# Two row tiles at once: spreading the sampling positions with pairs of 54-row matmuls

## The chip, the cores and the metric

One Trainium2 chip, all 8 cores. Each core computes one image of the batch by itself, with the same program; no data goes between cores. The metric is the device time of one execution, in microseconds, on the slowest core. The engines are called PE (matrix engine), DVE (vector), ACT (scalar, activations), POOL (general) and SP (issues transfers).

## What is computed

A block of a vision network on an image of 56 x 56 x 64: a layer norm, a deformable convolution (DCNv3) with 16 groups of 4 channels and 9 points, an MLP, then one attention layer and a mixture of 8 experts on the 3136 tokens. What matters here is the sampling of the deformable convolution, cut to its core:

```python
x1 = depthwise_conv(layer_norm(x))
off = x1 @ off_w.T + off_b                 # (H, W, 16 groups, 9 points, 2)
m = softmax(x1 @ mask_w.T + mask_b)        # over the 9 points
px, py = grid + off                        # a position in the padded image
sampled = bilinear(img, px, py)            # zero outside, 4 channels a group
out = (sampled * m).sum(points)
```

## The kernel before

Bilinear sampling is done without a gather. For each group g and point p, a hat function max(0, 1 - |px - column|) gives the weight of each column of the image, and the same in y the weight of each row. The image's 56 columns times two halves of rows stand on 112 partitions. A matmul of the column weights `hx` (112 x tokens) with the table `tab` of the group's image (112 x 116, that is 29 rows of 4 channels) gives for 128 tokens the values of each row, and DVE multiplies these by the row weights `hy` and adds them up.

**Blocks, groups, tiles.** The tokens are cut into 7 blocks, of 3, 4, 4, 4, 4, 3 and 3 tiles (`BLOCK_TILES`): tiles of 128 tokens where a block has three, 124 where it has four, so that a block has 384 or 496 tokens. The sampling stage runs over blocks t, over the 16 groups g, over tiles l. `tile` (L491) on PE issues nine fp32 products, one per point, into one of two buffers `t_ps`; the trace records each fp32 matmul as two. DVE reduces the tile (L840, four reductions), and waits in each direction are counted by `s_t` and `s_tf`.

**How the weights get onto 112 partitions.** The position px of one group and point is one value per token, and it must stand on all 112 partitions. That is done by a matmul with a selection matrix, `broadcast` (L477): px is kept as three fp16 parts (whole, fraction, rest) in `xfr`; a chunk of 36 rows of each part is copied by SP into `stk`, three copies per chunk (`load_chunk`, L375), so that 3 x 36 = 108 partitions stand above each other. `sel` has for each of the 36 rows a matrix of 108 x 112 with three ones (the third scaled by `FRAC`). One fp16 matmul of 108 rows, 112 columns of weights and 496 (or 384) moving columns adds the three parts and spreads them. There is one such matmul per group and point, 1008 in all, made two groups ahead (`ahead`).

**The ring.** These matmuls write into a ring of two PSUM banks, `ring[:, n % 2]`, with n the place in one list, `sequence`. ACT reads each entry (`dx_abs`, L601) as |px - column| into `ab`; later DVE makes `hx` of it, three points at a time (`x_weights`, L784). `s_fill` counts the entries filled and `s_free` those read:

```python
def fill(n):
    wait(pe, s_free, n - 1)
```

So entry n waits until entry n - 2, which stood in the same bank, has been read. Into the ring go, too, the position matmuls (four per block) and the token matmuls (one per tile) that prepare the next block (`at_half`). On PE a ring matmul stands after every third product of the last three tiles of a group (`p % 3 == 2 and share(t, l) >= 0`); ACT takes the entries in the same order, three in the first half of a group and six in the second, behind its own two passes over `dy` (L595, L599). Ahead of the first tile PE spreads the first two groups, 18 matmuls in a row.

After the sampling stage comes the token stage (MLP, attention, experts) with its helper for matmuls in L1121; the change doesn't touch it.

Of the kernel before, what the change touches and what calls it, by code (L numbers as in the profile page):

```python
# [56 lines left out]
NCH = GP // CH  # L57
YC = RY * CG
# [34 lines left out]
def const_tables():  # L93

    sel = np.zeros((3, CH, CH, KH), np.float16)
    for j in range(CH):
        sel[0, j, j] = 1.0
        sel[1, j, j] = 1.0
        sel[2, j, j] = FRAC
# [15 lines left out]
        "c_sel": sel.reshape(3 * CH, CH * KH),  # L115
# [84 lines left out]
def conv_stage(nc, d, samp_dram, sem, tokens_in):  # L200
    with ExitStack() as ctx:
# [7 lines left out]
        sel = sb("sel", [3 * CH, CH, KH], F16)  # L209
# [21 lines left out]
        stk = sb("stk", [3 * CH, NCH, TB], F16)  # L231
# [61 lines left out]
        CONSTS = 16 * 11  # L293
        LNS, PXS, MSS = 7, 10, 4
# [38 lines left out]

        before = [*early_order, *(("px", g, p) for g in (-2, -1) for p in range(P))]
        sequence = [(None, *x) for x in before]
        for t in range(NBLK):
            for h in range(2 * G):
                if ahead(t, h // 2) < GROUPS:
                    sequence += [(t, "px", h // 2, p) for p in (range(3, P) if h % 2 else range(3))]
                if h in at_half(t):  # L340
                    sequence.append((t, *at_half(t)[h]))
# [21 lines left out]
        def _(sp):  # L363
# [11 lines left out]
            def load_chunk(pb, c, bc_before):  # L375

                if c == 0:
                    wait(sp, s_xfr, pb + 1)
                elif bc_before is not None:
                    wait(sp, s_fill, bc_before)  # L380
                rows, half = (c % 2) * CH, c // 2
                for k in range(3):
                    sp.dma_start(stk[k * CH:(k + 1) * CH, c, :],
                                 xfr[rows:rows + CH, k, half * TB:(half + 1) * TB]).then_inc(s_stk[c], 16)
# [35 lines left out]
            for c in range(NCH):  # L420
                sp.wait_ge(s_stk[c], 48 * NBLK)

        @block.tensor
        def _(pe):
# [52 lines left out]
            def broadcast(t, g, p):  # L477

                j = (g + 2) % G * P + p
                if j % CH == 0:  # L480

                    if t is None:
                        pe.wait_ge(s_stk[0], 48)
                    else:
                        pe.wait_ge(s_stk[j // CH], t * 48 + (48 if g + 2 < G else 96))
                fill(use(t, "px", g, p))
                n = block_tokens(ahead(t, g) // G)
                nc.tensor.matmul(bank(t, "px", g, p)[0:KH, 0:n], sel[:, j % CH, :], stk[:, j // CH, 0:n],  # L488
                                 start=True, stop=True).then_inc(s_fill, 1)

            def tile(t, g, l):  # L491
# [3 lines left out]
                for p in range(P):  # L495
                    if l == 0 and p % 3 == 0:
                        pe.wait_ge(s_hx, 3 * (t * G + g) + p // 3 + 1)
                    first = p * TB + l * m
                    i = nc.tensor.matmul(t_ps[0:m, n % 2, p, 0:YC], hx[:, g % 2, first:first + m], tab[:, g * YC:(g + 1) * YC],  # L499
                                         start=True, stop=True)  # L500
                    if p == P - 1:
                        i.then_inc(s_t, 1)
                    if ahead(t, g) < GROUPS and p % 3 == 2 and share(t, l) >= 0:
                        broadcast(t, g, 3 * share(t, l) + p // 3)
# [12 lines left out]
            for g in (-2, -1):  # L517
                for p in range(P):
                    broadcast(None, g, p)
# [16 lines left out]
        def _(act):  # L536
# [95 lines left out]
            for t in range(NBLK):  # L632
                for g in range(G):
                    for part in range(2):
# [6 lines left out]
                        if ahead(t, g) < GROUPS:  # L641
                            dx_abs(t, g, range(3, P) if part else range(3))
# [11 lines left out]
        def _(dve):  # L654
# [62 lines left out]
            def positions(pb, t, part):  # L717
# [21 lines left out]
                elif part == 5:  # L739
# [3 lines left out]
                    for c in range(NCH):  # L743
                        wait(dve, s_stk[c], pb * 48)
# [951 lines left out]
```

## Time and profile before

| | us |
|---|---|
| median of 3 runs (1715.4 to 1715.75) | 1715.46 |
| the profiled execution | 1715.23 |
| its span on the slowest core | 1713.4 |
| PE busy in the span | 1580.0 (92%) |
| DVE | 1294.0 (76%) |
| ACT | 1067.2 (62%) |
| POOL | 759.2 (44%) |

The span runs from the first to the last instruction of a core; the execution's own time is some 2 us longer. A row of the timeline gives start, length, engine, line, operation, output and inputs, and how many records were merged into it ("x6"); in brackets stands the time that the engine was idle before, and what ended it. A matmul's end is modelled, so rows of one engine overlap. PEld stands for the weight loads of PE.

### The profile page before, as it was taken

How to read it: one execution, taken by the hardware profiler on the slowest of the kernel's cores; microseconds unless marked ns; L12 is line 12 of the kernel's file. 1: busy time of each engine (PE TensorE's matmuls, PEld its weight loads, DVE VectorE, ACT ScalarE, POOL GpSimd, SP SyncE). 2: the span in 40 equal slices, each digit the busy share in tenths (PEclk: the TensorE clock that was granted, in tenths of full speed). 3: DMA queues.
4: the chain of work that ended last, by engine and by line, in shares of the span. 5: the costliest groups of instructions: out<-in, count | busy, mean ns of one | idle time of the engine just before them, and what ended most of it. 6: DMA issues, size and time to landing. Idle time of an engine off the chain costs nothing. (4 is left out here: it accounts for less than half of the span.)

```text
span 1713.4 us, 29029 instructions; the slowest of 8 cores (1711.0 to 1713.4 us)
## 1 busy us (share of the span) xinstructions
PE 1580.0 (92%) x10433; PEld 1261.1 (74%) x10433; DVE 1294.0 (76%) x4224; ACT 1067.2 (62%) x1626; POOL 759.2 (44%) x859
## 2 busy tenths in 40 slices
PE   4899899999999999999999999968869997999998
PEld 2688888989899889998999999955643332455556
DVE  6699989998999899989999999953227887332222
ACT  2677777778777878887877788822127774322221
POOL 3789777876885454445544444431012331000000
PEclk9999999999999999999999999975559998555555
DMA  1100000000000000000000000010000000000000
GB/s 46 35 1 4 9 4 1 9 4 4 2 9 5 7 1 9 10 2 1 9 10 1 9 9 2 1 24 1 1 0 1 1 1 1 0 3 3 3 4 7
DMA packets 22813, 10.85 MB, mean 6 GB/s; under 512 B 18752, under 2 KB 22362, under 8 KB 22663
## 3 DMA queue, kind: packets, MB, share of 16 engines
q1 hardware_dynamic: 22668, 8.98, 2.1%
q8 instruction: 83, 1.36, 0.3%
q14 instruction: 62, 0.51, 0.1%
HBM read 4.37 MB, written 1.61 MB: 3 GB/s over the span
## 5 line engine op out<-in xcount | busy, mean ns | idle before, releaser
L499 PEld LDWEIGHTS t_ps<-tab,hx 112*124 112x124 f32 (+1 forms) x7200 | 929.9, 190 | 85.6 <-DVE acc L840 60.2
L499 PE MATMUL t_ps<-tab,hx 112*124 112x116 f32 (+1 forms) x7200 | 952.7, 273 | 37.7 <-DVE acc L840 36.1
L610 ACT ACTIVATE ab<-ring,hat_bias 112x496 f32<-112x496 f32 (+1 forms) x1008 | 629.5, 634 | 213.3 <-PE ring L488 209.9
L840 DVE CUSTOM_DVE_ANT_0 t_ps<-t_ps,hy 124x261 f32<-124x261 f32 (+1 forms) x1600 | 635.2, 457 | 62.0 <-PE t_ps L499 61.7
L488 PE MATMUL ring<-stk,sel 108*112 108x496 f16 (+1 forms) x1008 | 361.0, 359 | 6.2 <-ACT ab L610 3.4
L794 DVE TENSOR_SCALAR hx<-ab 112x1488 f32<-112x1488 f32 (+1 forms) x336 | 330.4, 983 | 9.7 <-POOL hy L902 7.2
L881 POOL TENSOR_TENSOR dy<-iota_y,py 128x522 f32<-128x522 f32 x224 | 224.2, 1001 | 237.9 <-DVE hx L794 237.8
L902 POOL TENSOR_TENSOR hy<-dy,mask 128x522 f32<-128x522 f32 x224 | 212.8, 971 | 169.1 <-DVE hx L794 161.6
L840 DVE DVE_READ_ACCUMULATOR2_ANT acc<- 124x1 f32 (+1 forms) x1600 | 221.7, 139 | 0.0
L488 PEld LDWEIGHTS ring<-stk,sel 108*112 108x112 f16 x1008 | 133.8, 133 | 12.6 <-ACT ab L610 9.6
L1609 POOL TENSOR_TENSOR stat<-stat,half_power 128x4 f32<-128x4 f32 (+1 forms) x21 | 19.8, 944 | 274.3 <-DVE stat L1427 274.3
L1306 ACT ACTIVATE he<-fc_c,w_1b 128x512 f32<-128x512 f32 (+1 forms) x56 | 35.8, 641 | 159.1 <-PE fc_c L1121 158.4
L1545 DVE TENSOR_TENSOR prod<-moe_ps,g_w 128x512 f32<-128x512 f32 x25 | 17.3, 692 | 150.0 <-PE moe_ps L1121 150.0
L1306 ACT ACTIVATE e<-s_ps 128x1024 f32<-128x1024 f32 x98 | 95.0, 1021 | 44.0 <-PE s_ps L1121 44.0
L1121 PEld LDWEIGHTS moe_ps<-w,he 128*128 128x128 f32 x400 | 87.2, 330 | 37.6 <-issue 37.6
L599 ACT ACTIVATE dy<-dy 128x1044 f32<-128x1044 f32 (+1 forms) x112 | 109.4, 977 | 2.1
L595 ACT ACTIVATE dy<-dy 128x1044 f32<-128x1044 f32 (+1 forms) x112 | 108.8, 972 | 0.0
L1620 POOL TENSOR_TENSOR qd<-zq,slot 128x512 f32<-128x512 f32 x49 | 49.6, 1043 | 113.0 <-DVE zq L1474 113.0
L930 POOL TENSOR_TENSOR x<-x,tap_product 64x224 f32<-64x224 f32 x96 | 93.4, 973 | 7.5
L1121 PE MATMUL fc_c<-nt_c,w 64*128 64x512 f32 (+1 forms) x112 | 94.8, 1003 | 0.0
L1121 PE MATMUL moe_ps<-w,he 128*128 128x64 f32 x400 | 91.9, 424 | 0.0
L1121 PE MATMUL s_ps<-qd,kst 32*128 32x512 f32 x392 | 76.2, 673 | 14.2 <-POOL qd L1620 13.0
(160 smaller groups left out, 1227.8 us busy)
## 6 DMA issues: line engine op xcount, KB each, us to landing
stk<-xfr SPq DMA_DIRECT2D x84, 34.9 KB
sel<-in_c_sel_dram SPq DMA_DIRECT2D x1, 850.5 KB
x_in<-in_x_dram SPq DMA_DIRECT2D x6, 128.0 KB, 3.0
s_in<-samp_dram SPq DMA_DIRECT2D x6, 128.0 KB, 3.1
out_dram<-o_sb SPq DMA_DIRECT2D x6, 128.0 KB, 2.0
w<-in_w_dram SPq DMA_DIRECT2D x2, 256.0 KB
samp_dram<-samp SPq DMA_DIRECT2D x4, 124.0 KB
x_in<-in_x_dram SPq DMA_DIRECT2D x2, 224.0 KB, 5.2
```

Of the source, the lines that this page charges most:

```text
L488: nc.tensor.matmul(bank(t, "px", g, p)[0:KH, 0:n], sel[:, j % CH, :], stk[:, j // CH, 0:n], start=True, stop=True).then_inc(s_fill, 1)
L499: i = nc.tensor.matmul(t_ps[0:m, n % 2, p, 0:YC], hx[:, g % 2, first:first + m], tab[:, g * YC:(g + 1) * YC], start=True, stop=True)
L595: nc.scalar.activation(dy_of(u), dy_of(u), ACT.Abs).then_inc(s_da, 1)
L599: nc.scalar.activation(dy_of(u), dy_of(u), ACT.Relu, scale=-1.0, bias=1.0).then_inc(s_dr, 1)
L610: nc.scalar.activation(ab[:, v % 2, p, 0:n], bank(t, "px", g, p)[0:KH, 0:n], ACT.Abs, bias=hat_bias[:, 0:1]).then_inc(s_free, 1)
L794: V.tensor_scalar(hx[:, (g + 1) % 2].rearrange("q (p n) -> q p n", n=TB)[:, points, 0:n], ab[:, (ahead(t, g) - 1) % 2, points, 0:n], 1.0, ...
L840: i = V.tensor_tensor_reduce(out=tv, in0=tv, in1=hy[0:m, g % 2, l], scale=1.0, scalar=0.0, op0=ALU.mult, op1=ALU.add, accum_out=acc[0:m, g ...
L881: i = Q.tensor_tensor(dy_of(u)[:, at], iota_y[0:LT, :].unsqueeze(1).unsqueeze(1).to_broadcast([LT, n, P, RY]), of_block(py, u)[:, at], ALU ...
L902: i = Q.tensor_tensor(hy[:, u % 2, at], dy_of(u)[:, at], of_block(mask, u)[:, at], ALU.mult)
L930: Q.tensor_tensor(dst, dst, over_tokens(vec[:, 2:3]) if k == 0 else product, ALU.add).then_inc(s_tap, 1)
L1121: return nc.tensor.matmul(dst, lhs, rhs, start=start, stop=stop, **kw)
L1306: return nc.scalar.activation(dst, src, f, **kw)
```

## The change

The 108 rows become two stacks of 54 = 3 x 18 rows: rows of even number on partitions 0 to 53, rows of odd number on partitions 64 to 117. Each ring matmul then uses 54 rows, that is a half of the array of 64 rows, alternating between the halves. Two of them are issued back to back, into the two banks of the ring, behind one wait for both. A group's nine points become four pairs and one single, placed by `BROADCAST_AT`; ACT takes four entries in the first half of a group and five in the second.

```diff
+KT, CT = 64, CH // 2
...
-    sel = np.zeros((3, CH, CH, KH), np.float16)
-    for j in range(CH):
-        sel[0, j, j] = 1.0
-        sel[1, j, j] = 1.0
-        sel[2, j, j] = FRAC
+    sel = np.zeros((2, KT, CT, KH), np.float16)
+    for j in range(CT):
+        sel[:, j, j] = 1.0
+        sel[:, CT + j, j] = 1.0
+        sel[:, 2 * CT + j, j] = FRAC
...
-        stk = sb("stk", [3 * CH, NCH, TB], F16)
+        stk = sb("stk", [2 * KT, NCH, TB], F16)
...
+        STK = 96
...
+        BROADCAST_AT = {(0, 2): (0, 1), (0, 7): (2, 3), (1, 3): (4, 5), (1, 8): (6, 7), (2, 4): (8,)}
...
-                    sequence += [(t, "px", h // 2, p) for p in (range(3, P) if h % 2 else range(3))]
+                    sequence += [(t, "px", h // 2, p) for p in (range(4, P) if h % 2 else range(4))]
...
-                for k in range(3):
-                    sp.dma_start(stk[k * CH:(k + 1) * CH, c, :],
-                                 xfr[rows:rows + CH, k, half * TB:(half + 1) * TB]).then_inc(s_stk[c], 16)
+                for side in range(2):
+                    for k in range(3):
+                        first = side * KT + k * CT
+                        sp.dma_start(stk[first:first + CT, c, :],
+                                     xfr[rows + side:rows + CH:2, k, half * TB:(half + 1) * TB]).then_inc(s_stk[c], 16)
...
-            def broadcast(t, g, p):
-
-                j = (g + 2) % G * P + p
-                if j % CH == 0:
...
-                fill(use(t, "px", g, p))
+            def broadcast(t, g, points):
+
+                for p in points:
+                    j = (g + 2) % G * P + p
+                    if j % CH == 0:
...
+                fill(use(t, "px", g, points[-1]))
                 n = block_tokens(ahead(t, g) // G)
-                nc.tensor.matmul(bank(t, "px", g, p)[0:KH, 0:n], sel[:, j % CH, :], stk[:, j // CH, 0:n],
-                                 start=True, stop=True).then_inc(s_fill, 1)
+                for p in points:
+                    j = (g + 2) % G * P + p
+                    rows = slice(j % 2 * KT, j % 2 * KT + 3 * CT)
+                    nc.tensor.matmul(bank(t, "px", g, p)[0:KH, 0:n], sel[rows, j % CH // 2, :], stk[rows, j // CH, 0:n],
+                                     start=True, stop=True).then_inc(s_fill, 1)
...
-                    if ahead(t, g) < GROUPS and p % 3 == 2 and share(t, l) >= 0:
-                        broadcast(t, g, 3 * share(t, l) + p // 3)
+                    if ahead(t, g) < GROUPS and (share(t, l), p) in BROADCAST_AT:
+                        broadcast(t, g, BROADCAST_AT[share(t, l), p])
...
             for g in (-2, -1):
-                for p in range(P):
-                    broadcast(None, g, p)
+                for points in BROADCAST_AT.values():
+                    broadcast(None, g, points)
...
-                            dx_abs(t, g, range(3, P) if part else range(3))
+                            dx_abs(t, g, range(4, P) if part else range(4))
```

On PE, in a four-tile group, from the second tile on; before (`t_ps` rows are the products, `ring` rows the spreading matmuls, `ring_read` is the wait for ACT, `t_free` that for DVE):

```order
L499 MATMUL t_ps<-tab,hx 124x116 [waits t_free]
L499 MATMUL t_ps<-tab,hx 124x116 x2
L488 MATMUL ring<-stk,sel 112x496 [waits ring_read]
L499 MATMUL t_ps<-tab,hx 124x116 x3
L488 MATMUL ring<-stk,sel 112x496 [waits ring_read]
L499 MATMUL t_ps<-tab,hx 124x116 x3
L488 MATMUL ring<-stk,sel 112x496 [waits ring_read]
L499 MATMUL t_ps<-tab,hx 124x116 [waits t_free]
L499 MATMUL t_ps<-tab,hx 124x116 x2
L488 MATMUL ring<-stk,sel 112x496 [waits ring_read]
L499 MATMUL t_ps<-tab,hx 124x116 x3
L488 MATMUL ring<-stk,sel 112x496 [waits ring_read]
```

and with the change:

```order
L509 MATMUL t_ps<-tab,hx 124x116 [waits t_free]
L509 MATMUL t_ps<-tab,hx 124x116 x2
L498 MATMUL ring<-stk,sel 112x496 [waits ring_read]
L498 MATMUL ring<-stk,sel 112x496
L509 MATMUL t_ps<-tab,hx 124x116 x5
L498 MATMUL ring<-stk,sel 112x496 [waits ring_read]
L498 MATMUL ring<-stk,sel 112x496
L509 MATMUL t_ps<-tab,hx 124x116
L509 MATMUL t_ps<-tab,hx 124x116 [waits t_free]
L509 MATMUL t_ps<-tab,hx 124x116 x3
L498 MATMUL ring<-stk,sel 112x496 [waits ring_read]
L498 MATMUL ring<-stk,sel 112x496
```

Where one ring matmul followed every three products, two now follow every five, the second without a wait of its own, and the wait of the first is for the last entry of the pair, so for both banks.

On SP, in the start, the copies into `stk` ahead of the first tile; before:

```order
L373 DMA z<-in_c_z_row_dram 1x3248
L373 DMA x<-in_c_aug_dram 4x3136
L383 DMA stk<-xfr 36x496 [waits xfr_ready]
L383 DMA stk<-xfr 36x496 x11
L389 DMA w_out<-in_w_out_dram 65x64
```

and with the change:

```order
L377 DMA z<-in_c_z_row_dram 1x3248
L377 DMA x<-in_c_aug_dram 4x3136
L389 DMA stk<-xfr 18x496 [waits xfr_ready]
L389 DMA stk<-xfr 18x496 x23
L395 DMA w_out<-in_w_out_dram 65x64
```

A chunk takes six copies of 18 rows where it took three of 36, in all 24 for 12; the weights of the later stages are issued behind them.

## Rows read from the trace of the kernel before

**Rows 1.** The page's first line: span and number of instructions.

```profile
span 1713.4 us, 29029 instructions; the slowest of 8 cores (1711.0 to 1713.4 us)
```

**Rows 2.** Windows, four-tile blocks: stretch, its length, busy PE, weight loads, DVE, ACT, POOL; clock, DMA.

```profile
218.00:887.00 669.00, 648.38 (x5256) 606.94 (x5253) 616.99 (x2310) 530.75 (x754) 409.12 (x436) 1.00 0.02 5
```

**Rows 3.** Waits, 80 to 1120 us: who waits, for whom: us in total, times, longest.

```profile
ACT ab L610 <- PE ring L488: 203.7, 758, 1.7
...
PEld t_ps L499 <- DVE acc L840: 58.8, 72, 1.6
```

**Rows 4.** Timeline of PE in a four-tile group: start, us, instruction, [idle before].

```profile
550.98 0.38 PE L488 MATMUL ring<-stk,sel 108*112 108x496 f16 x1
...
554.64 0.37 PE L488 MATMUL ring<-stk,sel 108*112 108x496 f16 x1
554.85 0.81 PE L499 MATMUL t_ps<-tab,hx 112*124 112x116 f32 x6
555.49 0.38 PE L488 MATMUL ring<-stk,sel 108*112 108x496 f16 x1
...
560.62 0.38 PE L488 MATMUL ring<-stk,sel 108*112 108x496 f16 x1
```

**Rows 5.** Timeline of PE in the last block, three tiles a group.

```profile
1030.53 0.33 PE L488 MATMUL ring<-stk,sel 108*112 108x384 f16 x1
...
1038.00 0.33 PE L488 MATMUL ring<-stk,sel 108*112 108x384 f16 x1
```

**Rows 6.** Timeline of SP, 100 to 1140 us: the store of each block's samples.

```profile
217.69 0.37 SPq L410 DMA_DIRECT2D samp_dram<-samp  x1
...
886.64 0.26 SPq L410 DMA_DIRECT2D samp_dram<-samp  x1
...
1019.58 0.38 SPq L410 DMA_DIRECT2D samp_dram<-samp  x1
```

**Rows 7.** Timeline of PE's weight loads (PEld) in the same four-tile group.

```profile
554.54 0.13 PEld L488 LDWEIGHTS ring<-stk,sel 108*112 108x112 f16 x1
```

**Rows 8.** Timeline of PE in the attention stage.

```profile
1395.55 0.66 PE L1121 MATMUL mix_ps<-nd,ident 128*64 128x128 f32 x8
1396.14 1.14 PE L1121 MATMUL s_ps<-qd,kst 32*128 32x512 f32 x8
...
1398.73 1.70 PE L1121 MATMUL s_ps<-qd,kst 32*128 32x512 f32 x8 [0.46 <-POOL qd L1620]
1400.36 0.38 PE L1121 MATMUL kq_ps<-w_qkv,nt 65*128 65x128 f32 x1
```

**Rows 9.** Timeline of the weight loads there.

```profile
1400.36 0.41 PEld L1121 LDWEIGHTS kq_ps<-w_qkv,nt 65*128 65x128 f32 x3 [0.76 <-issue]
```

**Rows 10.** Timeline of PE: three products behind a wait for DVE.

```profile
504.94 0.91 PE L499 MATMUL t_ps<-tab,hx 112*124 112x116 f32 x6
```

**Rows 11.** Timeline of ACT in two four-tile groups: its reads of the ring.

```profile
534.57 1.22 ACT L610 ACTIVATE ab<-ring,hat_bias 112x496 f32<-112x496 f32 x2
...
555.05 0.68 ACT L610 ACTIVATE ab<-ring,hat_bias 112x496 f32<-112x496 f32 x1 [0.18 <-PE ring L488]
```

**Rows 12.** Timeline of ACT ahead of the first tile.

```profile
59.30 1.05 ACT L610 ACTIVATE ab<-ring,hat_bias 112x384 f32<-112x384 f32 x2 [0.19 <-PE ring L488]
60.54 0.58 ACT L610 ACTIVATE ab<-ring,hat_bias 112x384 f32<-112x384 f32 x1 [0.19 <-PE ring L488]
```

**Rows 13.** Timeline of PE in the start, three places.

```profile
15.90 0.64 PE L436 MATMUL ring<-ident,x_in 112*64 112x112 f32 x2 [15.90 <-DMA x<-in_c_aug_dram]
...
54.98 0.89 PE L488 MATMUL ring<-stk,sel 108*112 108x384 f16 x2 [2.75 <-DMA stk<-xfr]
...
61.18 0.57 PE L488 MATMUL ring<-stk,sel 108*112 108x384 f16 x1 [0.20 <-ACT ab L610]
```

**Rows 14.** Timeline of DVE in the start.

```profile
20.92 0.50 DVE L699 TENSOR_SCALAR x<-xpad,dw_taps,vec 64x448 f32<-64x448 f32 x1 [3.54 <-ACT xpad L552]
```

**Rows 15.** Timeline of SP's queue: the first chunk loads.

```profile
51.18 9.21 SPq L383 DMA_DIRECT2D stk<-xfr  x12
```

More of the change, by code:

```diff
@@ L114, in const_tables @@
         "c_slot": slot.reshape(TP, 16),
-        "c_sel": sel.reshape(3 * CH, CH * KH),
+        "c_sel": sel.reshape(2 * KT, CT * KH),
         "c_hat_bias": hat_bias,
@@ L208, in conv_stage @@
         ident = tokens_in.ident
-        sel = sb("sel", [3 * CH, CH, KH], F16)
+        sel = sb("sel", [2 * KT, CT, KH], F16)
         hat_bias = sb("hat_bias", [KH, 1])
@@ L420, in _ @@
             for c in range(NCH):
-                sp.wait_ge(s_stk[c], 48 * NBLK)
+                sp.wait_ge(s_stk[c], STK * NBLK)
         @block.tensor
@@ L475, in tokens @@
                 i.then_inc(s_fill, 1)
-            def broadcast(t, g, p):
-                j = (g + 2) % G * P + p
-                if j % CH == 0:
[L482 to L485, printed above, removed]
-                fill(use(t, "px", g, p))
-                n = block_tokens(ahead(t, g) // G)
-                nc.tensor.matmul(bank(t, "px", g, p)[0:KH, 0:n], sel[:, j % CH, :], stk[:, j // CH, 0:n],
-                                 start=True, stop=True).then_inc(s_fill, 1)
+            def broadcast(t, g, points):
+                for p in points:
+                    j = (g + 2) % G * P + p
+                    if j % CH == 0:
+                        if t is None:
+                            pe.wait_ge(s_stk[0], STK)
+                        else:
+                            pe.wait_ge(s_stk[j // CH], t * STK + (STK if g + 2 < G else 2 * STK))
+                fill(use(t, "px", g, points[-1]))
+                n = block_tokens(ahead(t, g) // G)
+                for p in points:
[3 more added lines that the diff above has]
+                                     start=True, stop=True).then_inc(s_fill, 1)
             def tile(t, g, l):
@@ L743, in positions @@
                     for c in range(NCH):
-                        wait(dve, s_stk[c], pb * 48)
+                        wait(dve, s_stk[c], pb * STK)
                     dve.wait_ge(s_pc, s + 7)
```

## The prediction

> **What bounds the kernel now.** I read the cores first, then the busy time of the engines by stage, then the waits, then single groups of the sampling stage on the timeline. All eight cores end within 2.4 us of each other [rows 1], so one tells the story; its profiled execution took 1715.2 us, against a median of 1715.46 us of the runs. The change touches the sampling stage and the start before it, nothing of the token stage. In the four blocks of four tiles TensorE (PE) is busy for 648.4 of 669 us, DVE for 617.0, ACT for 530.8, and the granted clock is 1.00 [rows 2]. When PE stops in this stage it is for DVE (58.8 us on its weight loads, in 72 waits); a wait of PE for ACT to read a ring bank is not among the long ones, while ACT waits 203.7 us for PE to fill one [rows 3]. So PE sets the pace, DVE is some 5% behind it, and the ring has slack.
>
> The stage repeats one pattern. A four-tile group that waits for nothing lasts from one last ring matmul to the next, 550.98 to 560.62: 9.64 us, for nine ring matmuls and 36 table products (each is two records, so "x6" is three). Three products take 0.64 us (554.85 to 555.49), 0.213 each; a ring matmul adds 0.21 [rows 4]. In three-tile groups nine ring matmuls come every 7.47 us [rows 5]; with 384 columns for 496 one is good for some 0.165, so that 27 products have 0.22 each. The four blocks of four tiles took 669.0 us from store to store, 167.2 each, the sixth block 132.9 [rows 6].
>
> **What a pair costs.** Today weights are loaded ahead: the ring matmul of 554.64 has its load at 554.54 [rows 4, 7]. All matmuls of this stage use the full array; the new ring matmuls take half of its rows, and PE must go over to half-array tiles and back, five times a group. No switch between 64 and 128 rows stands in this stage, but the attention stage switches all the time [rows 8]: scores on row tiles of 32 begin at 1396.14, where the matmuls of 64 columns before them end at 1396.21 by the record; full-array matmuls begin at 1400.36, where the scores before them end at 1400.43. Both start 0.07 us ahead of the recorded end. Without a switch it is 0.16: the ring matmul ends at 555.01, the product starts at 554.85 [rows 4]. So a switch delays the start by 0.09. And the load behind it is not ahead: that of 1400.36 starts with its own matmul, after 0.76 us without a load [rows 9]. A product whose load is not ahead costs 0.10 more: the three behind a stop take 0.91 us, others 0.81 [rows 4, 10]. For the ring's own load I take 0.05, the middle of 0 and 0.10, as it brings 112 columns of fp16 where a product's brings 124 of fp32. In sum 0.09 + 0.05 before and 0.09 + 0.10 behind: **0.33 us for each block of ring matmuls**, between 0 (a switch between 64 and 128 rows might be free) and 0.5; I take the value of the switches that stand there. The Trainium skill has a rule that speaks against the change: changing the tiling mode drains TensorE (TensorEngine Tiling (Array Packing), Key Properties); by that rule there are ten drains a group, and the starts at 1396.14 and 1400.36 agree, with the unhidden load on top.
>
> Do the two of a pair share one stream? The eight score records of 1396.14, 512 columns each on four row tiles, take 1.14 us [rows 8]; one after another at the ring's own rate (0.21 for 496 columns) they would need 1.7 or more. I take it that they do. A pair then costs 0.21 + 0.33 = 0.54 instead of 0.42, the single 0.54 instead of 0.21: a four-tile group grows by 4 x 0.12 + 0.33 = 0.81 us, a three-tile group by 4 x (0.495 - 0.33) + 0.33 = 0.99.
>
> **The wait for both banks.** A pair may start only when ACT has read both entries before it. From the start of a ring matmul to ACT's read is 0.41 (554.64 to 555.05), two reads in a row take 1.22 [rows 4, 11], and from the end of a read to the released matmul it is 0.06 (60.54 + 0.58 to 61.18) [rows 12, 13]; with the load that is 0.41 + 0.05 + 1.22 + 0.06 = 1.74 us from pair to pair. PE's own way is 0.54 + 5 x 0.213 = 1.61. It waits 0.13, three times a group, 0.39; the single needs one read only and waits for nothing, and the first pair has 16 products ahead of it. In three-tile groups two reads take 1.05 [rows 12], the loop at most 0.41 + 0.05 + 1.05 + 0.06 = 1.57, against 0.495 + 5 x 0.22 = 1.60: no wait.
>
> A plain four-tile group is thus 9.64 + 0.81 + 0.39 = 10.84, a three-tile one 7.47 + 0.99 = 8.46.
>
> **The sum.** Sixteen plain groups of four tiles make 154.2 of the 167.2 us of a block; the other 13.0 are the next block's position and token matmuls and the waits for DVE. DVE is busy for 617.0 / 4 = 154.2 us of a block, less than the 173.4 of sixteen new groups, so its waits go; the other matmuls stay, and each now stands beside a ring that is emptied in pairs. I take 7.5 of the 13.0, between 0 and 13: 180.9, **+13.7 a block, +55 for four**. The sixth block: 16 x 8.46 + 6 = 141.4, +8.5 on 132.9. The first block is like it, but starts slowly for other reasons: +5, between 0 and 13. The last block spreads in 14 of its groups: +14.
>
> **The start.** Three small terms. The selection constant shrinks from 108 x 4032 to 128 x 2016 values of 2 bytes, 871 to 516 KB; PE's first matmul waits for the last constant until 15.90, and DVE stands 3.54 us before its first tap at 20.92 [rows 13, 14]: a gain between 0 and 3.5, I take 1.7. The chunk that the first ring matmul waits for (54.98, released by the transfer) now takes six issues instead of three, at 9.21 / 12 = 0.77 each [rows 13, 15]: +2.3 if an issue costs the same with half the rows, 0 if it goes by rows; I take 2.3, as the row gives a price per issue alone. The 18 ring matmuls ahead of the first tile come two per 1.24 us; in pairs a round is a matmul of 0.57, two reads of 1.05 and 0.06, 1.68: six rounds, 0.44 more each, +2.6 [rows 12, 13]. Net +3.2. Later chunks take twice the issues, some 18 us of a block's 167, four groups ahead of their use: nothing. ACT's reads keep their number and order, split four and five: nothing, while its 79% leave room; if they didn't, the loop of 1.74 would be longer.
>
> In sum 55 + 8.5 + 5 + 14 + 3.2 = 86: 1715.2 + 86 = **1801 us**.
>
> **Rivals.** *Switches of 64 and 128 rows are free.* Then a pair is one stream, 0.21, and saves 0.84 a group, but the loop of 1.69 stands against 0.21 + 1.07 = 1.28: three waits of 0.41 take 1.23 back. +0.39 over 64 groups is 25 us, part of it where PE waits for DVE now; three-tile groups come out about even (3 x 0.25 against 4 x 0.165). With the start: 1715 to 1745, about 1730. The rows of two kinds of switch speak against it. The Trainium skill puts the speedup at up to 2x for a contraction of 64 rows or fewer (TensorEngine Tiling (Array Packing), Theoretical Speedup); by that rule alone this is the case. Chance 0.06.
>
> *The halves don't run together.* The second matmul of a pair adds its stream: 0.84, less the 0.39 of ring waits that it covers, on 64 groups 29 us; 4 x 0.165 on 46 three-tile groups 30: 1860. The change would then not do what it says. The 1.14 us of eight score records speaks against it; fp16 and 64-row tiles stand in no row. Chance 0.06.
>
> *Faster: PE gets out of DVE's way.* If a pair cost one stream and ACT gave both banks back within 1.28 us, DVE would be the bound: 154.2 for 167.2 in four blocks, 52 us less, 1715.2 - 52 + 3.2 = 1666. It decides where the loop of 1.74 falls under 1.28; two reads alone take 1.22. Chance 0.03.
>
> **How the numbers follow.** The forecast has 0.82, the rest (a lower granted clock once PE stands more often, for one) 0.03. A measurement of this kernel can tell 0.2%, 3.4 us, from no change. Faster by more: 0.04, the third rival and a corner of the others; within: 0.02, the low end of the first; slower: 0.94. Around 1801 the ring's unhidden load is good for 5 x 0.05 us on 110 groups, some 20 either way with the ring wait behind it, the 7.5 of the blocks for 30, the start for 4. They won't all go one way: 1760 to 1845, which leaves out most of the three rivals, 0.15, and little else.
>
> **What would show it.** Right: the stretch of the four-tile blocks grows to about 724 us, plain groups to 10.8, those of the last block to 8.5; loads start with their matmul on both sides of each pair; the two of a pair start together; PE waits for ACT's reads, some 64 x 0.39 = 25 us in sum; its waits for DVE nearly go; the clock stays at 1.00. Wrong: products that follow a pair by 0.21 with their load ahead (free switches), a second half that starts 0.2 after the first, DVE busy over 95%, or a clock below 1.00 in this stage.

## The result: 1914 us, and where the time went

The changed kernel takes **1914.44 us** (median of 4 runs, 1912.3 to 1915.01) against 1715.61 of the kernel before on the same chip: a ratio of 1.116 (95% interval 1.1135 to 1.1179). One of the four executions of the kernel before, at 1760.29 us, fell into the chip's slower state; it counts in that median, but not in the ratio. The kernel is slower, as forecast, but by 199 us and not by 86: the time lies outside the range of 1760 to 1845.

The cores come first. Before, all eight ended within 2.4 us [rows 1]. With the change (span and mean granted clock of each core of the profiled execution):

```profile
core 2: 1913.1 us, clock 0.889
...
core 5: 1809.8 us, clock 0.884
core 6: 1840.4 us, clock 0.885
core 7: 1884.1 us, clock 0.889
```

The same program on equal amounts of work ends 103 us apart; in the four runs the early cores change places, and the slowest always ends at 1910 to 1913. Core 5, at 1809.8, is close to the forecast of 1801. So most of the miss is something that core 5 was spared. The stores of each block's samples (timeline of SP, slowest core) say where, beside [rows 6]:

```profile
333.30 0.38 SPq L416 DMA_DIRECT2D samp_dram<-samp  x1
...
1064.11 0.25 SPq L416 DMA_DIRECT2D samp_dram<-samp  x1
...
1206.04 0.39 SPq L416 DMA_DIRECT2D samp_dram<-samp  x1
1335.52 0.36 SPq L416 DMA_DIRECT2D samp_dram<-samp  x1
```

and on core 5 the first one:

```profile
234.35 0.38 SPq L416 DMA_DIRECT2D samp_dram<-samp  x1
```

| stretch | before | after, core 2 | more | forecast |
|---|---|---|---|---|
| up to the first block's store | 217.69 | 333.30 | **+115.6** | +8.2 (start 3.2, block 5) |
| four blocks of four tiles | 668.95 | 730.81 | +61.9 | +55 |
| sixth block | 132.94 | 141.93 | +9.0 | +8.5 |
| last block (its store before: 1135.48) | 115.90 | 129.48 | +13.6 | +14 |
| the rest of the span | 577.9 | 577.6 | -0.3 | 0 |

Everything but the first block came as forecast, within 7 us. Inside a four-tile group (timeline of PE, slowest core), beside [rows 4]:

```profile
602.30 0.42 PE L498 MATMUL ring<-stk,sel 54*112 54x496 f16 x2
602.65 1.34 PE L509 MATMUL t_ps<-tab,hx 112*124 112x116 f32 x10
604.05 0.42 PE L498 MATMUL ring<-stk,sel 54*112 54x496 f16 x2
604.39 1.34 PE L509 MATMUL t_ps<-tab,hx 112*124 112x116 f32 x10
605.66 0.41 PE L498 MATMUL ring<-stk,sel 54*112 54x496 f16 x1
606.00 3.77 PE L509 MATMUL t_ps<-tab,hx 112*124 112x116 f32 x32
609.71 0.42 PE L498 MATMUL ring<-stk,sel 54*112 54x496 f16 x2
```

The two of a pair are one row of 0.42 us, as long as the single at 605.66 (0.41): they do run together. Behind each ring block (a pair or the single) the next product starts 0.34 to 0.35 later, where a ring matmul took 0.21 before. The single, which doesn't wait, comes 1.61 us after the pair before it (604.05 to 605.66), a pair that waits for both banks 1.75 (602.30 to 604.05): the forecast had 1.61 and 1.74. The weight loads (PEld, same core) start with their matmuls, where before they went 0.10 ahead [rows 4, 7]:

```profile
602.30 0.13 PEld L498 LDWEIGHTS ring<-stk,sel 54*112 54x112 f16 x2
602.65 1.16 PEld L509 LDWEIGHTS t_ps<-tab,hx 112*124 112x124 f32 x10 [0.22 <-issue]
```

The waits of these four blocks (333 to 1064 us; us in total, times, longest):

```profile
PEld t_ps L509 <- issue: 77.2, 350, 0.3
PEld ring L498 <- ACT ab L620: 35.4, 148, 0.2
PEld t_ps L509 <- DVE acc L850: 9.0, 22, 0.7
```

The first row is the product's load that now starts only behind the ring block, 0.22 us of standstill each; the second the wait for both banks; the third, the wait for DVE, has shrunk to 9.0 us (the same four blocks had 33.9 in 41 waits before, the whole stage 58.8 [rows 3]).

**The first block** is different. Its beginning on the slowest core, and the place on core 5 where things change (both timelines of PE):

```profile
71.04 1.63 PE L509 MATMUL t_ps<-tab,hx 112*128 112x116 f32 x6 [0.67 <-ACT ab L620]
72.60 0.57 PE L498 MATMUL ring<-stk,sel 54*112 54x384 f16 x2
73.10 2.48 PE L509 MATMUL t_ps<-tab,hx 112*128 112x116 f32 x10
```

```profile
84.34 3.33 PE L509 MATMUL t_ps<-tab,hx 112*128 112x116 f32 x14
87.60 0.57 PE L498 MATMUL ring<-stk,sel 54*112 54x384 f16 x2
88.10 1.37 PE L509 MATMUL t_ps<-tab,hx 112*128 112x116 f32 x10
```

The same five products take 2.48 us at 73.10 and 1.37 at 88.10, the pair 0.57 ahead of it and (in later rows) 0.37. TensorE runs at the lower of its two levels, 1.2 GHz, up to 88.1 us on core 5, and at 2.4 GHz from there on. On core 2 that comes only here:

```profile
327.39 5.76 PE L509 MATMUL t_ps<-tab,hx 112*128 112x116 f32 x32
333.08 0.42 PE L498 MATMUL ring<-stk,sel 54*112 54x496 f16 x2
```

It is the border of the first two blocks, where 16 products stand in a row without a ring block. The rise on core 5 falls right behind the seven products of 84.34, the longest row inside the first block, which comes once in a group, where two groups meet; the rises at 156.5, 268.1 and 284.6 us on three more cores fall behind such a row too, which on the same cores had come several times before without a rise. The trace's record of the clock begins with the rise, at 71.3 to 74.3 us on the eight cores of the kernel before, and after the change at 88.1 (core 5), 156.5 (core 6), 268.1 (core 7), 284.6 (core 3) and, on the other four cores, 330.1 to 333.2. The windows don't show it: they put the clock at 1.00 in both stretches, for want of a record.

```profile
71.00:333.30 262.30, 262.20 (x1058) 212.95 (x1058) 131.78 (x455) 109.41 (x191) 102.08 (x155) 1.00 0.02 6
333.30:1064.10 730.80, 711.11 (x5284) 580.31 (x5282) 617.23 (x2315) 508.04 (x758) 387.52 (x436) 1.00 0.02 5
```

The first row counts PE as busy for all of its 262 us, with DVE (131.78) and ACT (109.41) half idle: it is the length of a matmul that shows the level, not the busy share or the clock column.

### The profile page after: what moved, and what is told of

It is laid out like the page before. It is cut to its first block and busy times, and to the rows that moved or that the text cites. A ratio compares the mean times of both kernels' runs of the same rounds, so it can differ in the third digit from the quotient of the medians.

```text
span 1913.1 us, 29113 instructions; the slowest of 8 cores (1809.8 to 1913.1 us)
## 1 busy us (share of the span) xinstructions
PE 1789.2 (94%) x10433; PEld 1306.0 (68%) x10433; DVE 1284.0 (67%) x4224; ACT 1036.3 (54%) x1626; POOL 713.0 (37%) x859
## 3 DMA queue, kind: packets, MB, share of 16 engines
HBM read 4.02 MB, written 1.61 MB: 3 GB/s over the span
## 5 line engine op out<-in xcount | busy, mean ns | idle before, releaser
L509 PE MATMUL t_ps<-tab,hx 112*124 112x116 f32 (+1 forms) x7200 | 1043.7, 299 | 6.1 <-DVE acc L850 3.9
L620 ACT ACTIVATE ab<-ring,hat_bias 112x496 f32<-112x496 f32 (+1 forms) x1008 | 590.6, 632 | 415.4 <-PE ring L498 415.2
L804 DVE TENSOR_SCALAR hx<-ab 112x1488 f32<-112x1488 f32 (+1 forms) x336 | 315.6, 939 | 8.6 <-ACT ab L620 8.6
L498 PE MATMUL ring<-stk,sel 54*112 54x496 f16 (+1 forms) x1008 | 239.9, 426 | 23.1 <-ACT ab L620 9.7
L498 PEld LDWEIGHTS ring<-stk,sel 54*112 54x112 f16 x1008 | 74.0, 129 | 106.0 <-ACT ab L620 48.9
L940 POOL TENSOR_TENSOR x<-x,tap_product 64x224 f32<-64x224 f32 x96 | 66.4, 692 | 7.5
```

Source lines behind the costliest of these rows:

```text
L498: nc.tensor.matmul(bank(t, "px", g, p)[0:KH, 0:n], sel[rows, j % CH // 2, :], stk[rows, j // CH, 0:n], start=True, stop=True).then_inc(s_f ...
L620: nc.scalar.activation(ab[:, v % 2, p, 0:n], bank(t, "px", g, p)[0:KH, 0:n], ACT.Abs, bias=hat_bias[:, 0:1]).then_inc(s_free, 1)
L804: V.tensor_scalar(hx[:, (g + 1) % 2].rearrange("q (p n) -> q p n", n=TB)[:, points, 0:n], ab[:, (ahead(t, g) - 1) % 2, points, 0:n], 1.0, ...
L940: Q.tensor_tensor(dst, dst, over_tokens(vec[:, 2:3]) if k == 0 else product, ALU.add).then_inc(s_tap, 1)
```

## The experiments

**Theory A:** the sampling stage behaves as forecast; what was missed is the level of TensorE's clock in the first block. It starts at 1.2 GHz and is kept there by the breaks that the ring blocks make in PE's stream, until a longer run of products without one happens to come. **Rivals:** the pairs or the waits for ACT hold the clock down as such (B); it rises and falls again (C); the half-array matmuls do it, not the breaks (A2); and on the other term, the loss of the later blocks: the wait for both banks costs nothing and all of it is the change of array size (D), or the change of array size is cheap and the loss comes from the ring's waits (E, F).

### A longer run of products at the start: two ways

The first moves ring blocks in one group of 112:

```diff
+        FIRST_AT = {(1, 3): (0, 1), (1, 8): (2, 3), (2, 2): (4, 5), (2, 6): (6, 7), (2, 8): (8,)}
...
+            return FIRST_AT if (t, g) == (0, 0) else BROADCAST_AT
```

> The changed kernel, but in the very first group of the sampling stage the five ring blocks stand behind its products 13, 18, 21, 25 and 27 in place of 3, 8, 13, 18 and 23, so that PE begins the stage with 13 products in a row. Nothing else differs. Theory A (it is the breaks by ring blocks that held the granted clock at 1.2 GHz through the first block; where PE once has a longer unbroken run of products it goes to 2.4 GHz and stays there): the rise comes on all cores within some 10 us of the first product, at 75 to 80 us, the first block takes about 145 us from its first product, and the time is near 1810 us (1800 to 1822), that is 0.945 of the changed kernel, and near what the one core took that rose at 88.1 us (span 1809.8). Rival B (the pairs or the waits for ACT as such keep the clock low at the start, wherever they stand): nothing moves, 1910 to 1920. Rival C (it rises, but falls back with the blocks of the second group): between, with two stretches of 421 ns products in the profile.

Measured: 1913.11 us (ratio 1.1154, 1.1138 to 1.1169), no gain; yet six cores of the profiled execution ended at 1802 to 1807, and two, 6 and 7, at 1911. On those six the clock rose at 74.0 to 77.3 us, on the two at 333. The beginning on core 1 and on core 6:

```profile
70.74 4.88 PE L515 MATMUL t_ps<-tab,hx 112*128 112x116 f32 x26 [0.67 <-ACT ab L626]
75.55 0.37 PE L504 MATMUL ring<-stk,sel 54*112 54x384 f16 x2
```

```profile
70.78 5.90 PE L515 MATMUL t_ps<-tab,hx 112*128 112x116 f32 x26 [0.67 <-ACT ab L626]
76.61 0.57 PE L504 MATMUL ring<-stk,sel 54*112 54x384 f16 x2
```

The same 13 products took 4.88 us on core 1, where the rise fell into them, and 5.90 on core 6, where it did not. The expectation of 1810 missed, since the metric is the slowest core and the rise was expected on all; rivals B and C are at odds with the six cores all the same. The other three runs had two or three such late cores each, in all 10 of 32. A run of 13 products brings the rise on most cores, not on all; why not on the others is not settled.

The second puts 16 products, whose results are overwritten, ahead of the first tile:

```diff
+                    pe.wait_ge(s_tf, 1)
+                    pe.wait_ge(s_hx, 3)
+                    for k in range(16):
+                        nc.tensor.matmul(t_ps[0:LT, 0, k % P, 0:YC], hx[:, 0, k % P * TB:k % P * TB + LT], tab[:, 0:YC],
+                                         start=True, stop=True)
```

> The changed kernel with 16 more products ahead of the first tile; they write the bank of that tile, which the tile's own products overwrite, so the result stays as it was. Theory A: an unbroken run of some 7 us of products stands at the start, the granted clock rises to 2.4 GHz in or right behind it on all cores (by about 80 us), and the time is that of the experiment with the moved first blocks plus what the 16 products take, 4 to 7 us: about 1815 us (1805 to 1828). Rival B: 1914 + 7 = about 1920 us, with the rise where it was, at 270 to 335 us on most cores.

Measured: **1810.89 us** (1810.74 to 1811.33; ratio 1.0558, 1.0543 to 1.0573), rises at 74.1 to 76.9 us on all eight cores, spans 1805.1 to 1809.0. In the timeline of PE the five products between two pairs are back at 1.37:

```profile
70.69 6.26 PE L537 MATMUL t_ps<-tab,hx 112*128 112x116 f32 x32 [0.67 <-ACT ab L625]
...
79.45 1.37 PE L509 MATMUL t_ps<-tab,hx 112*128 112x116 f32 x10
```

Theory A holds: 16 more products make the kernel 103.6 us faster. The clock in the first block is worth 104 of the 199 us, the mechanics of the change the other 95, in which the 16 products' own 6.1 us stand (70.69 to 76.79). The first block's store comes at 232.56, 14.9 us later than before the change; without the 6.1 that is 8.8, where the forecast had 8.2.

### What keeps the clock down: half arrays, or breaks?

First the pairs at the same places, but on the full array, without any change of array size:

```diff
-                    rows = slice(j % 2 * KT, j % 2 * KT + 3 * CT)
+                    rows = slice(0, KT + 3 * CT)
```

(with `sel` of 118 rows, zeros in the other stack, and `stk` set to zero at the start).

> The changed kernel with the same pairs at the same places and the same order of the ring, but each ring matmul takes all rows 0 to 117 of the array (the selection matrix has zeros for the other stack, the unused rows are set to zero at the start): two matmuls one after the other in place of two at once, and no change between half and full array. Theory A (the half-array matmuls break PE's stream; waits for ACT alone don't hold the clock): rise at 71 to 78 us on all cores, as before the change, and no switch cost: the pair costs its two streams, 0.42 us, and what is left of the loss is the ring's wait for two banks, on four-tile groups 3 waits of about 0.25 us: 1745 to 1780, about 1757 us. Rival B (pairs and their waits hold the clock down): the first block stays at the low level, 1850 to 1870. Rival D (nearly all the loss of the other blocks is the switch, the wait for both banks costs nothing): 1718 to 1735.

Measured: **1759.21 us** (ratio 1.0258, 1.0243 to 1.0272), rises at 75.6 to 79.5 us, the four-tile blocks at 697.2 us: theory A, to 2 us. Pairs and waits for ACT don't hold the clock. The same number prices pairs without half arrays: 44 us over the kernel before, 28 of them in the four-tile blocks (697.2 for 669.0), that is 0.44 a group, so rival D is out. The wait for both banks is longer here than in the changed kernel, as the second of a pair comes one stream later.

Then this kernel with stops added in the first block only: PE waits for the end of its own last product ahead of a ring block, and for the end of the ring block behind it.

```diff
+                        if t == 0 and p == P - 1:
+                            pe.wait_ge(s_t, n + 1)
+                        elif t == 0:
+                            i.then_inc(s_brk, 1)
+                            count[0] += 1
+                            pe.wait_ge(s_brk, count[0])
                         broadcast(t, g, points)
+                        if t == 0:
+                            pe.wait_ge(s_fill, use(t, "px", g, points[-1]) + 1)
```

> The kernel with pairs on the full array, and in the first block alone PE is made to wait for the end of its last product ahead of each ring block, and for the end of the ring block ahead of the next product. So each place that has a change between half and full array in the changed kernel has a stop of about the same length, some 0.2 to 0.4 us, with no half-array matmul anywhere. Theory A1 (the stops in the stream hold the granted clock at 1.2 GHz): the rise comes late, behind 150 us on most cores, and the first block takes 245 us or more in place of 155: 1840 to 1900 us. Rival A2 (it is the half-array matmuls as such, not the stops): the rise comes by 90 us on all cores, as without the stops, and the time is 1759 plus 80 blocks of matmuls by two stops of some 0.3 us: 1795 to 1815.

Measured: 1912.33 us (ratio 1.1149, 1.1133 to 1.1164), with not one half-array matmul; rises at 355.1 us on one core and 373.8 to 376.4 on seven, the first block's store at 376.03. This is the side of A1, and more than its 1840 to 1900: the first block took 303 us from its first product (72.92), 58 more than the 245 with which the range began. Stops alone are enough to hold the clock. But these are longer than the ones in the changed kernel, so each half was run alone: the stop ahead of the ring block,

> Half of the experiment with stops: pairs on the full array, and in the first block PE waits for the end of its last product ahead of each ring block, but not for the end of the ring block behind it: one stop for each ring block in place of two, about as much standstill in sum, some 0.4 us for each, as the two changes of array size have in the changed kernel, 0.5 us at the lower level. If stops of this share are enough by themselves, with no half-array matmul: a late rise as in the changed kernel, on most cores behind 150 us, and a time of 1830 to 1890 us. If the half-array matmuls have their own part in it: the rise comes by about 95 us on all cores, and the time is 1759 plus 80 stops of some 0.2 us, 1770 to 1785.

and the stop behind it:

> The other half: in the first block PE waits for the end of the ring block ahead of the next product, but not for the product ahead of the ring block; some 0.3 us of standstill for each ring block, less than in the changed kernel. As above: a late rise and 1820 to 1880 us if stops alone are enough even at this share; a rise by about 95 us and 1768 to 1785 us if not.

Measured: 1767.58 us (ratio 1.0307, 1.029 to 1.0325), rises at 75.1 to 83.4, for the first; 1831.44 us (1825.61 to 1836.43; ratio 1.0675, 1.0645 to 1.0705), rises at 91.3 on one core and 145.9 to 229.3 on the others, for the second. How long these stops really were is read from the distance of two ring blocks at the lower level, in the timelines of PE. On the full array without stops:

```profile
72.84 0.85 PE L498 MATMUL ring<-stk,sel 118*112 118x384 f16 x2
...
75.60 0.85 PE L498 MATMUL ring<-stk,sel 118*112 118x384 f16 x2
```

with the stop ahead of the block,

```profile
73.83 0.89 PE L499 MATMUL ring<-stk,sel 118*112 118x384 f16 x2
...
76.89 0.89 PE L499 MATMUL ring<-stk,sel 118*112 118x384 f16 x2
```

with the stop behind it,

```profile
77.19 0.85 PE L498 MATMUL ring<-stk,sel 118*112 118x384 f16 x2
...
80.38 0.85 PE L498 MATMUL ring<-stk,sel 118*112 118x384 f16 x2
```

and with both:

```profile
78.10 0.89 PE L499 MATMUL ring<-stk,sel 118*112 118x384 f16 x2
...
81.59 0.89 PE L499 MATMUL ring<-stk,sel 118*112 118x384 f16 x2
```

Five products and a pair take 2.76 us without stops. In the changed kernel they take 2.91 (72.60 to 75.51), in which the pair streams once instead of twice; a second stream is 0.32 at this level (0.85 for two, 0.53 for the single at 86.73 of the kernel with the stop behind). So its standstill is 2.91 - (2.76 - 0.32) = 0.47 a block. In order:

| kernel | standstill per ring block in the first block, us | rise, us |
|---|---|---|
| pairs on the full array | 0 | 75.6 to 79.5 |
| and a stop ahead | 0.30 | 75.1 to 83.4 |
| and a stop behind | 0.43 | 91.3 to 229.3 |
| the changed kernel | 0.47 | 88.1 to 333.2 |
| full array, both stops | 0.73 | 355.1 to 376.4 |

The expectations named 0.4 for the stop ahead and 0.3 for the one behind; it was the other way round. So the early rise with the stop ahead, which by its expectation's words would speak for A2, came at a smaller standstill than it had assumed, and is no case for A2; the stop behind, at nearly the changed kernel's standstill, gave the late rise without half arrays. The changed kernel falls in its place in the order by its standstill alone: no part of the half-array matmuls as such is needed. That they have none was not tried, as half-array matmuls without a change of array size would need other neighbours; nor was the shorter stream of a pair, one for two, tried by itself.

### What one change of array size costs

The single of each group on the full array, pairs as in the change:

```diff
-                    rows = slice(j % 2 * KT, j % 2 * KT + 3 * CT)
+                    rows = slice(j % 2 * KT, j % 2 * KT + 3 * CT) if len(points) == 2 else slice(0, KT + 3 * CT)
```

> The changed kernel with its four pairs on half arrays, but the single of each group on the full array (zeros for the other stack), so that 8 of 10 changes of array size are left in a group, and the longest run without one grows to some 12 products where two three-tile groups meet. Theory A with the forecast's price of 0.33 us a block: 110 x 0.33 = 36 us less in all at 2.4 GHz, 1809.8 - 36 = about 1774 us (1762 to 1790), with a rise of the clock at one of the first borders of groups on all cores, at about 80 to 100 us. Rival B (the clock is held down as before): 1914 - 36 - some 5 more for the low level in the first block = about 1873. Rival E (a change of array size is cheap, the price is in the ring's waits): within 5 us of the changed kernel, or of 1810 if the clock rises.

Measured: 1795.33 us (1782.58 to 1798.04; ratio 1.0452, 1.0419 to 1.0486). Seven cores ended at 1777.0 to 1780.7, with rises at 85.8 to 89.7 us in or right behind the run of 12 products where two groups meet; core 5, where it came at 121.0, at 1792.0. So the clock part of theory A holds on most cores, and the slowest one set the time, 5 us above the expectation's 1790; in the run of 1782.58 us all eight cores ended at 1777.5 to 1780.8. The price is read from a group (timeline of PE):

```profile
506.71 1.34 PE L509 MATMUL t_ps<-tab,hx 112*124 112x116 f32 x10
507.88 0.37 PE L498 MATMUL ring<-stk,sel 118*112 118x496 f16 x1
508.09 3.68 PE L509 MATMUL t_ps<-tab,hx 112*124 112x116 f32 x32
511.70 0.42 PE L498 MATMUL ring<-stk,sel 54*112 54x496 f16 x2
```

Five products up to the single take 1.17 us instead of 1.27, the single 0.21 instead of 0.34, the 16 products behind it 3.61 instead of 3.71 (rows of 604.39 to 609.71 above): 0.10 + 0.13 + 0.10 = 0.33 us for one block's way in and out. The four-tile blocks say much the same: 706.1 us (247.77 to 953.84 by their stores) for 730.8 on core 2 of the changed kernel and 726.8 on its core 5 (234.35 to 961.10), 0.39 and 0.32 for each of 64 groups. Rivals B and E are out.

The other direction is to have more of them: nine single ring matmuls on half arrays, at the old places, with the 16 products at the start.

```diff
-        BROADCAST_AT = {(0, 2): (0, 1), (0, 7): (2, 3), (1, 3): (4, 5), (1, 8): (6, 7), (2, 4): (8,)}
+        BROADCAST_AT = {(s, q): (3 * s + q // 3,) for s in range(3) for q in (2, 5, 8)}
```

> The changed kernel with the 16 extra products ahead of the first tile, and its nine half-array ring matmuls one by one, behind every third product as before the change: 18 changes between half and full array in a group in place of 10, no pair and no wait for two banks. If a ring block on half the array costs its stream and 0.33 us, whatever is in it: four-tile groups 9.64 + 9 x 0.33 = 12.6 us, three-tile groups 10.4, in all 1811 + 64 x 1.7 + 46 x 1.9 = about 2005 us, up to 2030 with 0.35. Rival F (what the pairs lost is the wait for two banks and the later places, a change of array size is cheap): near the kernel before and its start, 1720 to 1800. If the granted clock, once risen, also falls again where the longest run of products is three: 2100 or more.

Measured: 1976.18 us (ratio 1.1521, 1.1505 to 1.1536). One ring matmul and three products, twice:

```profile
624.93 0.41 PE L498 MATMUL ring<-stk,sel 54*112 54x496 f16 x1
625.28 0.91 PE L509 MATMUL t_ps<-tab,hx 112*124 112x116 f32 x6
626.11 0.41 PE L498 MATMUL ring<-stk,sel 54*112 54x496 f16 x1
```

1.18 us from one to the next, 0.85 before the change (0.21 + 0.64 [rows 4]): 0.33 again, with no pair and no wait for two banks. Rival F is out. The sum of 2005 was some 30 us too high. The plain four-tile group, 12.55 (622.58 to 635.13), is within 0.05 of the expected 12.6; but against the kernel with the 16 products alone the four blocks grew by 91.5 us (818.5 for 727.0) and not by 64 x 1.7 = 109, so what lies beside the plain groups must have shrunk, and the first block by 19.5 (its store at 252.06 for 232.56) and not by 16 x 1.9 = 30. In spite of 18 changes a group, and blocks of three-tile groups in which no more than three products stand in a row, the clock rose at 71.2 to 73.9 us and stayed at 1.00 to the end of the sampling stage (1395.6 or later): once up, the breaks didn't bring it down.

### The two terms of the start

New stacks and transfers alone, with the ring matmuls one by one at their old places and over all rows of both stacks (so that `sel` grows to 128 x 4032 values, with zeros for the other stack):

```diff
-                for k in range(3):
-                    sp.dma_start(stk[k * CH:(k + 1) * CH, c, :],
...
+                for side in range(2):
+                    for k in range(3):
+                        first = side * KT + k * CT
+                        sp.dma_start(stk[first:first + CT, c, :],
```

> The kernel before, with nothing but the new stacks: two of 54 rows at partitions 0 and 64 and six transfers per chunk in place of three. The ring matmuls stand where they stood, one by one, on rows 0 to 117 of the array. If the layout costs only what was forecast for the start (three more issues of 0.77 us ahead of the first chunk, and a selection matrix that is larger, not smaller): before + 2 to 4 us, 1717.5 to 1720. Rival (the twelve further issues a block come in SP's way, or stores and chunks are late for the ring): a block grows too, 1725 or more, with PE waiting for a chunk on the slowest core.

Measured: 1717.23 us (ratio 1.0011, 1.0002 to 1.002), 1.7 us above the kernel before and just under the 2 to 4 expected. The first ring matmul comes 2.6 us later than before [rows 13]:

```profile
57.58 0.89 PE L498 MATMUL ring<-stk,sel 118*112 118x384 f16 x2 [4.85 <-DMA stk<-xfr]
```

and the four-tile blocks stay at 668.9 us: the further transfers cost their issues at the start and nothing later. Of the 2.6 us, 0.5 stand in PE's first matmul already (16.40 for 15.90 [rows 13]), behind a larger constant, which leaves 2.1 for three more issues. The 24 issues ahead of the first tile take 17.91 us (timeline of SP), 0.75 each, where 12 of twice the rows took 0.77 each [rows 15].

And the kernel before, its selection constant loaded last and waited for only by the first ring matmul:

```diff
+            sp.dma_start(sel[:].rearrange("k j r -> k (j r)"), d["c_sel"]).then_inc(s_sel, 16)
...
+                        pe.wait_ge(s_sel, 16)
```

> The kernel before, with the selection constant (871 KB) issued last of the constants and waited for only by the first ring matmul, so that PE and DVE start on the other ten. This is the forecast's term for the smaller constant taken alone: between 0 and 3.5 us less, 1712 to 1715.5, about 1713.5. Rival (the start is set by the image's own loading or by ACT behind it): no change, 1715.4.

Measured: 1713.81 us (median of 11 runs) against 1715.54; ratio 0.999 (0.9981 to 0.9999). PE's first matmul starts at 14.69 instead of 15.90 [rows 13], and the first store comes 1.3 us earlier; about 1713.5 had been expected. It is the only version here that is ahead of both kernels, by 0.1%, which is less than what one measurement of this kernel can tell.

## Why the prediction was wrong

- **The step that failed** is the first block's "+5, between 0 and 13". It was sized "like [the sixth block]", which runs at 2.4 GHz, and so took for granted that the clock rises at the start as it did before the change. With the start it measured 115.6, 107 more than forecast; the kernel with 16 more products shows that 104 of the miss are the clock. The text did name "a clock below 1.00 in this stage" as what would make it wrong, but within a rest of 0.03 and with no price. The rows to ask were there. Before the change the first product starts at 68.24 and the clock rises at 71.3 to 74.3 on every core, in a stream in which ring matmuls stand but no standstill (timeline of PE, kernel before):

```profile
68.24 1.63 PE L499 MATMUL t_ps<-tab,hx 112*128 112x116 f32 x6 [0.67 <-ACT ab L610]
69.66 0.53 PE L488 MATMUL ring<-stk,sel 108*112 108x384 f16 x1
69.98 1.47 PE L499 MATMUL t_ps<-tab,hx 112*128 112x116 f32 x6
...
72.63 0.33 PE L488 MATMUL ring<-stk,sel 108*112 108x384 f16 x1
72.79 0.82 PE L499 MATMUL t_ps<-tab,hx 112*128 112x116 f32 x6
```

The change was forecast to put a standstill behind every few products, and the question whether the rise survives that was not asked. With it, the forecast would have had a second case, of which only one end can be read from [rows 5, 13]: ring matmuls at the start take 0.57 where later ones of the same size take 0.33, so a whole first block at that level would cost some 0.7 of its 149 us (68.24 to 217.69) more, an estimate of 109.
- **A block of ring matmuls on half arrays costs 0.33** (forecast 0.33, bounds 0 and 0.5): right in sum, 0.33 by the single on the full array and 0.33 by nine singles. Of its parts the way in measured 0.10 for 0.14 and the way out 0.23 for 0.19, so two small errors cancel, which is luck. The Trainium skill states that changing the tiling mode drains TensorE (TensorEngine Tiling (Array Packing), Key Properties). The trace agrees, with 0.22 us of standstill ahead of the product's load behind a ring block.
- **The halves run together**: right; 0.42 for two against 0.41 for one. The gain, one stream of 0.21 a pair, is real, and 0.33 a block is paid for it.
- **The wait for both banks**, 1.74 from pair to pair against 1.61: right, 1.75 and 1.61. In sum the loads' waits for ACT are 35.4 us in 148 waits, not 25; by the 0.10 of the way in, some 15 of them are the change of array size (an estimate).
- **The blocks**: plain groups of 10.84 and 8.46 forecast, 10.89 and 8.45 measured (singles at 663.22 and 674.11, at 1242.76 and 1251.21, slowest core); the four-tile blocks gave +61.9 for +55 (on core 5, by its stores at 234.35 and 961.10, +57.8), the sixth +9.0 for +8.5, the last +13.6 for +14.
- **The start**: first product at 71.04 instead of 68.24, +2.8 for +3.2. The price of three more issues (2.1 for 2.3) was seen alone, and the gain of the smaller constant in PE's first matmul at 13.88 in place of 15.90 (2.0 for 1.7).
- **The rivals**: free switches and halves that don't run together are refuted by the rows above; the faster case never came near, as a ring block came 1.61 us behind the one before it at best (604.05 to 605.66), with five products between them, and not 1.28.

So with the clock at the level that it had assumed, the sum comes out within 10 us: 1801 against 1810.89 with the 16 products, which themselves take 6.1 us. The Trainium skill counts the cost of the clock's ramp as under 1% of a typical kernel's span (TensorE: Matmul & The Clock Gate, What's actually happening). Here it is 104 of 1914 us, 5.4%, and the measurement decides.

## What to carry to other kernels

Before summing what a change costs in PE's stream, look up where the clock rises in the profile, and what PE did without a break ahead of it; if the change breaks that stretch, price a first stage at the lower level as a case of its own. Read the level off the length of one kind of matmul, core by core, not off the busy share. A visit to half arrays has to save more than its way in and out: here each visit of a pair saved 0.21 us and cost 0.33, and the single's visit saved nothing; at these prices it would take two pairs in one visit to gain (an estimate, not tried).

## What was not expected

- Equal programs on eight cores took between 1809.8 and 1913.1 us, by where the clock happened to rise: the spread of the cores was the first sign, and a few products more or less ahead decided over 100 us.
- PE counted as busy for 262.2 of 262.3 us while it ran at 1.2 GHz, and the mean granted clock of the core that ended last (0.889) is higher than that of the first (0.884): neither column shows the loss.
- What keeps the clock down at the start doesn't bring it down later: with 18 changes of array size a group it stayed at 1.00 for 1324 us.
